# Attention scores as 64 fp32 matmuls of 32x32x77 instead of 128x128 matmuls over split parts

## The diff under test

Queries and keys stay whole in fp32 on chip, one ScalarE copy each out of PSUM; the split parts, the stacked copies, the block-diagonal keys and the DRAM scratch for keys go. The scores of a unit are 64 matmuls, one for each of 4 tiles, 4 groups of 32 tokens and 4 heads, each with 32 rows, 32 columns of weights and 77 moving columns. They stand as one block behind the values' product. Each head's scores have a PSUM bank of their own (0 to 3). The output projection writes bank 0, which is also head 0's; late values' tiles write bank 1; queries write bank 4, which is also the first of the values' product. ScalarE copies the values' product to a whole tile, then rounds it to the high part; GpSimd, no longer VectorE, subtracts for the low part, except in the last unit. One softmax half is now a pair of heads over all 512 tokens.

```diff
-SBANK, QBANK, OBANK, VBANK = 0, 2, 3, 4
+SBANK, OBANK, LATE_V_BANK = 0, 0, 1
+VBANK, QBANK = 4, 4
+SCOLS = 4 * 77
...
+        keys_s = sbuf("keys", [P, G, CTX], F32)
+        q_s = sbuf("queries", [P, 2, S], F32)
+        vq_s = sbuf("values", [P, 2, 2, 3, C // 2], F32)
+        a_whole = sbuf("attention", [P, S], F32)
...
         def scores_of(i):
-            s = psum[:, SBANK:SBANK + 2, :].rearrange("p t (n c) -> p (t n) c", n=2)
-            return s[:, :, 0:PAIR].rearrange("p n (e k) -> p n e k", k=KEYS)
+            s = psum[:, SBANK + 2 * i:SBANK + 2 * i + 2, 0:SCOLS]
+            return s.rearrange("p e (t k) -> p t e k", t=TT)
...
@@ gpsimd, for each unit u @@
                 if unit(u + 1):
                     normalise(u + 1, 1)
+                if 0 <= u < UNITS - 1:
+                    attention_lo(u)
                 for n in x_tiles(u):
                     x_lo(n)
                 if unit(u + 2):
                     normalise(u + 2, 0)
@@ scalar @@
-            def queries_hi(u):
+            def move_queries(u):
                 act.wait_ge(q_ready, u + 1)
...
+                nc.scalar.activation(q_s[:, u % 2, :], psum[:, QBANK, :], ACT.Copy).then_inc(q_moved, 1)
             def attention_hi(u):
...
                 act.wait_ge(pv_ready, u + 1)
...
+                if u >= 1:
+                    act.wait_ge(al_done, u)
+                nc.scalar.activation(by_quadrant(a_whole[:, :]), values_psum(), ACT.Copy).then_inc(pv_moved, 1)
+                act.wait_ge(pv_moved, u + 1)
+                nc.scalar.activation(hi, a_whole[:, :], ACT.Copy).then_inc(ah_done, 1)
@@ vector, for each unit u @@
                 if u - 6 >= 0:
+                    output(u - 6, u - 6, OBANK)
                 if unit(u + 1):
                     transpose(u + 1, 0)
-                if unit(u):
-                    attention_lo(u)
                 if unit(u + 2):
                     shift(u + 2, 0)
+                    shift(u + 2, 1)
                 if unit(u + 1):
                     transpose(u + 1, 1)
                 if unit(u + 2):
                     inverse_sums(u + 2, 0)
-                if unit(u + 3):
-                    queries_lo(u + 3)
+                    inverse_sums(u + 2, 1)
-                if unit(u + 2):
-                    shift(u + 2, 1)
-                    inverse_sums(u + 2, 1)
@@ tensor @@
+            def queries(u):
...
+                    pe.wait_ge(q_moved, u)
+                    if u >= 3:
+                        pe.wait_ge(pv_moved, u - 2)
...
+                project(QBANK, wq_s, g, x_s[b % 2]).then_inc(q_ready, 1)
+            def scores(u):
+                b, g = u // G, u % G
+                pe.wait_ge(q_moved, u + 1)
...
+                    pe.wait_ge(sub_done, 2 * u)
+                if u - 8 >= 0:
+                    pe.wait_ge(out_done, u - 7)
+                elif u >= 3:
+                    pe.wait_ge(v_moved, min(FIRST_V + u - 2, len(V_ORDER)))
+                for t in range(TT):
+                    for q in range(Q4):
+                        for h in range(GH):
+                            rows = slice(h * HD, (h + 1) * HD)
+                            at = t * P + 32 * q
+                            last = nc.tensor.matmul(psum[32 * q:32 * q + 32, SBANK + h, t * KEYS:(t + 1) * KEYS],
+                                                    q_s[rows, u % 2, at:at + 32],
+                                                    keys_s[rows, g, b * KEYS:(b + 1) * KEYS], start=True, stop=True)
                 last.then_inc(s_ready, 1)
             def attend(u):
...
+                    pe.wait_ge(pv_moved, u)
...
+                pe.wait_ge(q_moved, min(u + 3, UNITS))
                 pe.wait_ge(tr_done, 2 * (u + 1))
...
+            def output(j):
+                pe.wait_ge(sub_done, min(2 * (j + 7) + 1, 2 * UNITS))
+                if j >= 1:
+                    pe.wait_ge(out_done, j)
+                if j % G == 0:
+                    pe.wait_ge(al_done, j + G)
+                project(OBANK, wo_s, j % G, a_s[j // G % 2], first_output=j == 0).then_inc(o_ready, 1)
...
             for u in range(UNITS - 1):
                 attend(u)
-                if unit(u + 3) and u + 2 >= STACKED:
-                    scores(u + 2, 0, lambda: queries(u + 3, FIRST))
-                    queries(u + 3, STEPS[1:])
-                    scores(u + 2, 1, lambda: output(u - G, FIRST))
-                    output(u - G, STEPS[1:])
-                    continue
...
                 if unit(u + 2):
+                    scores(u + 2)
                 if unit(u + 3):
                     queries(u + 3)
...
+                if u - G >= 0:
                     output(u - G)
```

More of the change, by code:

```diff
@@ L46 @@
 V_ORDER = [(A, 0), (BB, 0), (A, 1), (A, 2), (A, 3), (A, 4), (BB, 1), (BB, 2), (BB, 3), (BB, 4)]
-V_BANK = [OBANK, 4, 5, 6, 7, OBANK, OBANK, OBANK, OBANK, OBANK]
+V_BANK = [2, 3, 5, 6, 7, 5] + 4 * [LATE_V_BANK]
+FIRST_V = 6
 V_SLOTS = 3
@@ L107, in cross_attention @@
         wo_s = part(x_n, w_n, "p (s k n) -> p s k n", s=2, k=G)
[L108 to L112, removed]
+        assert x_n <= wva_n and x_n + w_n <= wva_at and 2 * x_n <= wk_n
+        keys_s = sbuf("keys", [P, G, CTX], F32)
+        q_s = sbuf("queries", [P, 2, S], F32)
+        vq_s = sbuf("values", [P, 2, 2, 3, C // 2], F32)
+        a_whole = sbuf("attention", [P, S], F32)
         work = sbuf("work", [P, STAGES * C], F32)
@@ L116, in cross_attention @@
         prob = (work[:, 0:PCOLS], work[:, PCOLS:2 * PCOLS])
-        pT = work[:, 2 * PCOLS:3 * PCOLS].rearrange("p (t n) -> p t n", t=TT)
+        pT = work[:, 2 * PCOLS:3 * PCOLS].rearrange("p (i t n) -> p i t n", i=2, t=TT)
         assert 3 * PCOLS + C <= STAGES * C
@@ L144, in cross_attention @@
         vq_in = [sem(f"vq_in{i}") for i in range(2)]
-        kd_in = [sem(f"kd_in{g}") for g in range(G)]
-        bias_in, k_stored, kd_first = sem("bias_in"), [sem(f"k_stored{i}") for i in range(2)], sem("kd_first")
-        warm_set, pad_zero, kd_zero, vq_zero = sem("warm_set"), sem("pad_zero"), sem("kd_zero"), sem("vq_zero")
+        bias_in, warm_set, pad_zero, vq_zero = sem("bias_in"), sem("warm_set"), sem("pad_zero"), sem("vq_zero")
         hi_done, lo_done = sem("hi_done"), sem("lo_done")
-        k_ready, k_hi, k_moved = sem("k_ready"), sem("k_hi"), sem("k_moved")
+        k_ready, k_moved = sem("k_ready"), sem("k_moved")
         v_ready, v_moved = sem("v_ready"), sem("v_moved")
@@ L269, in load_values @@
                         at = b * KEYS + key
-                        sp.dma_start(vq_s[32 * q + row:32 * q + row + count, b % 2, e, i, :].bitcast(F32),
+                        sp.dma_start(vq_s[32 * q + row:32 * q + row + count, b % 2, e, i, :],
                                      v_rows[at:at + count, e, :]).then_inc(vq_in[b % 2], 16)
@@ L289, in _ @@
             load_x(1)
-            store_keys(1)
-            store_v(0)
-            store_v(1)
+            for n in range(2):
+                store_v(n)
             wait_v_stored(0)
@@ L297, in _ @@
                 load_values(0, q)
[L298 to L307, removed]
+            for n in range(2, 6):
+                store_v(n)
             for u in range(UNITS - 1):
@@ L369, in _ @@
             nc.gpsimd.memset(warm, 1.0).then_inc(warm_set, 1)
[L370 to L380, removed]
+            nc.gpsimd.memset(vq_s[:, :, :, :, :], 0.0).then_inc(vq_zero, 1)
             pool.wait_ge(lo_done, LOADS)
@@ L390, in normalise, with attention_lo @@
                                         ALU.mult).then_inc(norm_done, 1)
+            def attention_lo(u):
+                a = a_s[u // G % 2]
+                pool.wait_ge(ah_done, u + 1)
+                nc.gpsimd.tensor_tensor(a[:, LO, u % G, :], a_whole[:, :], a[:, HI, u % G, :].bitcast(F32),
+                                        ALU.subtract).then_inc(al_done, 1)
             def x_lo(n):
@@ L410, in _ @@
                 if u == WO_UNIT:
-                    for k in range(G):
-                        if k not in WO_DVE:
-                            wo_lo(k)
+                    wo_lo(WO_POOL[0])
         @block.scalar
@@ L515, in _ @@
                     exponentials(u + 2, 1)
-                if unit(u + 3) and u + 3 >= STACKED:
-                    copy_twice(u + 3, 1, 1)
+                if unit(u + 3):
+                    move_queries(u + 3)
                 for n in V_IN.get(u, ()):
@@ L608, in _ @@
                 if u - 6 >= 0:
-                    output(u - 6, u - 6, out_bank(u - 6))
+                    output(u - 6, u - 6, OBANK)
                 if unit(u + 1):
@@ L612, in _ @@
                 if u == UNITS - 1:
-                    output(LATE - 1, LATE - 1, out_bank(LATE - 1))
-                if unit(u):
-                    attention_lo(u)
+                    output(LATE - 1, LATE - 1, OBANK)
+                    last_attention_lo()
                 if unit(u + 2):
                     shift(u + 2, 0)
+                    shift(u + 2, 1)
```

(123 more changed lines are left out.)

141 lines of the change are left out of this document (37 added, 104 removed).

## What the kernel has to compute

```python
q = heads(x @ to_q_w)                                  # 8 x 20 x 512 x 32
k, v = heads(ctx @ to_k_w), heads(ctx @ to_v_w)        # 8 x 20 x 77 x 32
p = softmax(einsum('bhqd,bhkd->bhqk', q, k) / sqrt(32))
out = merge(einsum('bhqk,bhkd->bhqd', p, v)) @ to_out_w + to_out_b + x
```

## Baseline

| what | value |
|---|---|
| time, median of 3 | 483.66 us |
| profiled execution: time, span | 483.85 us, 482.0 us |
| TensorE (PE) busy | 476.0 us, 99% of the span, 6033 matmuls |
| VectorE (DVE), ScalarE (ACT), GpSimd (POOL) busy | 373.7, 243.0, 163.5 us |
| share of the last chain: PE, of it the projections of L698 | 95%, 58% |
| from 250 to 300 us: PE, DVE, ACT, POOL busy | 50.00, 42.56, 28.99, 18.75 us |
| granted TensorE clock there, mean | 1.00 of full speed (0.996 over the span) |

### One profiled run, no edit

One profiled execution on the slowest core, in us unless ns is written; L12 is line 12 of the kernel. 1 busy time (PEld: TensorE's weight loads), 2 busy tenths in 40 slices (PEclk: granted clock), 3 DMA queues, 4 the chain that ended last, 5 costly groups with the idle time before them and its releaser, 6 DMA issues.

```text
span 482.0 us, 14077 instructions
## 1 busy us (share of the span) xinstructions
PE 476.0 (99%) x6033; PEld 403.7 (84%) x6033; DVE 373.7 (78%) x575; ACT 243.0 (50%) x391; POOL 163.5 (34%) x147
## 2 busy tenths in 40 slices
PE   8999999999899999999999999999999999999997
PEld 8999998888687888888888888887888878887886
DVE  5875355878888888888888888888888888888823
ACT  6755123443566555655566555665556654455200
POOL 2072123634743443434433333333334332232300
PEclk9999999999899999999999999999999999999999
DMA  8999212235444344433333344423443324211252
GB/s 298 351 319 378 70 54 75 75 80 146 155 121 110 99 112 125 112 98 101 125 122 98 79 104 117 143 84 98 131 128 88 98 75 111 69 45 45 70 173 109
DMA packets 52487, 60.12 MB, mean 125 GB/s; under 512 B 22602, under 2 KB 32810, under 8 KB 52394
## 3 DMA queue, kind: packets, MB, share of 16 engines
q1 hardware_dynamic: 52426, 59.24, 40.8%
HBM read 43.98 MB, written 16.86 MB: 126 GB/s over the span
## 4 chain that ended last, share of the span: by engine, by line
PE 95%; DVE 1%; DMA 1%; ACT 1%; POOL 0%; issue 0%; SPq 0%; ACTq 0%
PE psum L698 58%; PE psum L764 11%; PE psum L639 7%; PE psum L682 7%; PE psum L739 5%; PE psum L741 5%; PE psum L745 3%; DMA work<-wk 1%; DMA xstage<-xT 1%; DVE arena L528 0%; DVE work L556 0%; DVE smax L554 0%; POOL arena L395 0%; ACT arena L473 0%; DVE ssum L562 0%
## 5 line engine op out<-in xcount | busy, mean ns | idle before, releaser
L698 PE MATMUL psum<-arena 128*128 128x512 f32 (+1 forms) x1215 | 304.1, 394 | 0.0
L698 PEld LDWEIGHTS psum<-arena 128*128 128x128 f32 x1215 | 222.4, 189 | 40.8 <-issue 0.4
L389 POOL TENSOR_TENSOR work<-work,ssum 128x616 f32<-128x616 f32 x80 | 97.5, 1219 | 233.8 <-DVE ssum L564 224.8
L445 ACT ACTIVATE work<-work 128x616 f32<-128x616 f32 x80 | 57.7, 721 | 106.1 <-DVE work L556 106.1
L562 DVE TENSOR_REDUCE ssum<-work 128x8 f32<-128x616 f32 x80 | 63.6, 795 | 36.4 <-ACT work L445 35.0
L461 ACT ACTIVATE arena<-work 64x512 fp32r<-64x512 f32 x128 | 80.8, 631 | 3.4
L573 DVE STREAM_TRANSPOSE work<-work 128x640 f32<-128x640 f32 x80 | 67.1, 839 | 15.3 <-PE psum L764 15.3
L554 DVE TENSOR_REDUCE smax<-psum 128x8 f32<-128x616 f32 x80 | 62.9, 786 | 8.1 <-PE psum L745 7.9
L556 DVE TENSOR_TENSOR work<-psum,smax 128x616 f32<-128x616 f32 x80 | 64.0, 800 | 2.8
L764 PE MATMUL psum<-work,arena 32*32 32x128 f32 x3840 | 60.6, 278 | 0.0
L764 PEld LDWEIGHTS psum<-work,arena 32*32 32x32 f32 x3840 | 45.8, 103 | 16.7 <-issue 12.2
(11 more groups left out here) (29 smaller groups left out, 236.0 us busy)
## 6 DMA issues: line engine op xcount, KB each, us to landing
xstage<-xT SPq DMA_DIRECT2D x37, 256.0 KB, 4.3
io<-xT SPq DMA_DIRECT2D x35, 256.0 KB, 4.0
outT<-io SPq DMA_DIRECT2D x35, 256.0 KB, 3.2
arena<-v_scratch SPq DMA_DIRECT2D x96, 40.0 KB
k_scratch<-arena SPq DMA_DIRECT2D x4, 770.0 KB, 7.5
arena<-k_scratch SPq DMA_DIRECT2D x140, 19.2 KB, 2.0
work<-wk SPq DMA_DIRECT2D x8, 320.0 KB, 4.2
work<-wv SPq DMA_DIRECT2D x8, 320.0 KB, 6.0
```

What stands on the lines that cost most here:

```text
L389: nc.gpsimd.tensor_tensor(p, p, rows8(ssum, i).unsqueeze(3).broadcast_to([P, TT, 2, KEYS]), ALU.mult).then_inc(norm_done, 1)
L698: last = nc.tensor.matmul(psum[:, bank, cols], w[:, a, k, m * P:(m + 1) * P], moving[:, c, k, cols], start=(k == 0 and i == 0), stop=(k == ...
```

## Forecast, written ahead of the run

TensorE was taken as the bound; a 9.17 us unit saves 0.80 us in 32 units and 0.96 in 8: 483.7 - 33.3 = 450.4, plus 1.6 us for waits, predicted as 452 us, range 444 to 463.

## Timing with the edit

The kernel now needs 0.65% more time.

| | before | changed |
|---|---|---|
| time, median of 5 | 483.73 us | 486.73 us |
| range of the 5 | 483.62 to 484.41 us | 485.69 to 489.08 us |
| ratio to before, 95% interval | | 1.0065, 1.0037 to 1.0093 |
| profiled execution: time, span | 483.85, 482.0 us | 489.08, 487.2 us |
| TensorE matmul records | 6033 | 10673 |

The change makes the kernel 0.65% slower, where 6.5% faster was forecast. The profiled execution of the changed kernel is its slowest of five; its span is 5.2 us over that of before, the medians differ by 3.0 us.

The account below looks back on a forecast made before the run.

Parts of the forecast that it names:

- TensorE bounds the kernel, and what the change takes from it shortens the end: Whole kernel: TensorE is busy 99% of the span, so work taken from it shortens the end unless a new wait intervenes.
- The 96 small matmuls of the values' product take 1.44 us; by count 64/96 of it: Score block of each unit: its 64 matmuls, scaled by count from the values' product, would take 0.96 us.
- By columns, times 77/128; I take 0.75: Score block of each unit: scaled also by columns it would take 0.58 us; 0.75 us was taken.
- Thirty projections 6.88 us, the values' product 1.44: Steady unit on TensorE: thirty projection matmuls take 6.88 us and the values' product 1.44 us.
- The queries wait 0.1 us for the copy out of the shared bank: Bank 4 in each unit: queries wait for ScalarE to copy out the values' product, nearly covered by scores; 0.1 us.
- I add 1.6 us for waits: Start and around the output weights: waits where score banks, outputs and values share banks, 1.6 us in all.
- The strongest way to slower: Shared-bank chain and queries' wait cost over 1.5 us per unit, clock falls: units near 10.2, about 490 us; slower 0.05.

## Afterwards

### Why the prediction was wrong

The main cause: the scores of a unit, 64 small matmuls, were put at 0.75 us and take 1.56 us, 0.81 us more. Some of it came back elsewhere (below), so a steady unit takes 9.77 us where 9.17 was forecast. Forty times 0.60 us is 24 of the 35 us between the forecast of 452 us and the measured 486.7; the rest, about 11 us, is waiting in the first six and the last units, for which 1.6 us had been allowed. With the same scores done by 32 matmuls, on 64 tokens of weights each, the block took 0.88 us and the kernel 464.17 us, 22.6 us less than with 64 (by medians; 0.958 of before, the changed kernel 1.0065).

- "TensorE bounds the kernel, and what the change takes from it shortens the end": right. Between units 6 and 37 TensorE has no wait before or after, and the unit went from 9.97 to 9.77 us.
- "The 96 small matmuls of the values' product take 1.44 us; by count 64/96 of it": the step that failed. The loop has 48 matmuls. The profile counts 96 records, since a matmul on plain fp32 runs as two, each with its weight load. The right ratio was 128/96, 1.92 us by count; I compared matmuls of the program with records of the profile. The program's loop and the 3840 records for 40 units stood side by side.
- "By columns, times 77/128; I take 0.75": mostly wrong as well. Inside a block the records start 13.3 ns apart with 128 columns, 10.4 with 77, and 10.1 with 38 and 39. So from 128 to 77 columns a record gets about a fifth cheaper, not two fifths, and below that hardly at all. 128 records of 10.4 ns are 1.33 us, and about 0.24 for the change of form behind them gives the 1.56 us that were measured. Cutting each score matmul into two with the same columns in all gave 733.28 us (one execution).
- "Thirty projections 6.88 us, the values' product 1.44": nearly right. The projections took 7.03 us; the values' product only 1.18, since the scores behind it have the same tile form. With scores of 32x64 the same product took 1.42 us.
- "The queries wait 0.1 us for the copy out of the shared bank": that wait did not come in the steady units, where the copy ends 0.62 us ahead of the projections. The shared banks cost elsewhere: 3.1 us once, before the values' product of unit 5, and 2.6 us in the last units. With the copy put ahead of the output weights' copies the first wait was 1.1 us and the kernel took 485.39 us, not clearly less than the changed kernel.
- "I add 1.6 us for waits": too little. Up to unit 6 the changed kernel fell 8.3 us behind, with three waits of 6.0 us in all inside score blocks, the 3.1 us just named, and a stretch at 1.2 GHz in which thirty projections took 9.2 us instead of 7.0.
- What the waits inside the blocks are had no term in the sum: TensorE ran out of instructions. Putting 32 tiny matmuls at the program's start (1.1 us of work, 128 instructions) raised these waits from 6.0 to 70.8 us and the time to 589.12 us, and in units 0 and 1 they stood 128 instructions further on. With 16 of them the time was 511.63 us, and in a steady unit the wait stood 62 instructions behind its place with 32. Waits for data or for banks would not move with that count. The changed kernel has 22988 instructions, brought in 84 packets, the one before 14077 in 47. In its steady units the packets happen to move at times that leave TensorE supplied, so the changed kernel is one favourable case: of the two other placings that were run, one cost 25 us more and the other 102.

On this the Trainium skill, in "Runtime: NRT & Kernel Launch", section "Instruction fetch mechanics", says that instructions come in blocks of 16 KiB, 256 of them, by the sequencer's own queue, and that crossing a border is mostly hidden. The size agrees: 1.38 MB in 84 packets is 16.4 KB each, and 8911 more instructions came with 37 more packets. That it is hidden does not hold inside blocks of small matmuls, where the program with 32 matmuls at its start waited 1.2 to 2.5 us in each unit; the measurement decides.

The strongest way to slower that was named, a chain through shared banks that slows every unit to about 10.2 us, is not what happened either.

Still open: how far ahead a page of instructions is asked for. With the scores cut into two blocks the packet came about 1 us later against the values' product than in the changed kernel, and a wait of 0.2 to 1.0 us stood in most units, though the instructions were as many; no run settles why.

### What to carry to other kernels

Before scaling a group of small matmuls, divide the profile's records by the matmuls of the program: here plain fp32 counts double. Below some size a block costs mainly by records, here 10 to 13 ns each (10.1 with 38 columns, 13.3 with 128); so make each matmul wider (32x64 in place of 32x32 gave 22.6 us), do not cut it into shorter ones. A run of several hundred such instructions (448 in a unit here) can outpace the instruction supply; waits put down to issue in the middle of a block are the sign. If they appear, move the code by half a page of instructions, with a few small matmuls whose results are not used, before drawing any conclusion on its speed: the same kernel measured 486.7, 511.6 and 589.1 us with 0, 16 and 32 of them in front.

### What the runs showed of the hardware

- A small fp32 matmul costs 10 to 13 ns per record, weight load included, when 16 tiles take turns: starts are 13.3 ns apart with 128 columns, 10.4 with 77, 10.1 with 38 and 39. The Trainium skill, in "TensorE: Matmul & The Clock Gate", section "Part 3: Packing small matmuls — row/col tiling", puts about 4 ns on each further tile of a pack; the starts here are some three times as far apart in sustained blocks.
- A change of tile form cost about 0.24 us, by difference: the values' product took 1.18 us before scores of its own form, 1.42 before scores of 32x64, and 1.44 before 128x128 matmuls. Two more changes per unit, with four projections between two blocks of scores, went with 0.54 us more.
- In the stalled units that were looked up, TensorE went on 2.0 to 3.3 us after an instruction packet. By an estimate from 241 instructions to a packet (8911 more instructions came with 37 more packets), about 120 records with their weight loads, a packet of score matmuls is used up in some 1.3 us (10.4 ns each), and one of 128x128x512 projections would last some 28 us (0.23 us each).
- Behind some waits the granted clock fell to 0.50 (1.2 GHz), and not behind all. In the changed kernel it was 0.50 from 130.0 to about 140.5 us, after a wait of 3.08 us and with one of 2.62 us inside, and 1.00 behind waits of 1.44 and 1.98 us. In the kernel before it fell after a wait of 1.84 us, and fifteen projections took 5.0 us instead of 3.4.
